# One core, a four-layer graph network: tail tiles one per z tile, norms every fifth step, vectors summed on VectorE, four stores awaited later, one root moved

## What was changed

Six edits:

1. In block 1 the 32 two-column matmuls of `attention_columns` become `attention_products` and are queued behind `project0(1)`.
2. `root(T - 1)` moves behind `turned1(T - 2)` on ScalarE.
3. The fold bias and the mean of h are summed over K on VectorE (`sum_bias`, `mean_terms`, between the attention factors' arguments and their rows), and TensorE multiplies the sum once with a matrix of ones: 2 records for the bias, 4 for the mean. `turn_w2` and `bias_product` go ahead of products 2 and 3, and ScalarE evicts w2 ahead of folds 2 and 3.
4. The stores of the folds are awaited in the block that reads them or reuses their buffers; the end of block 1 no longer waits for the last one, the end of block 2 for none of them. The second fold's buffers are Projection2's xT.
5. Projection2's three finishing tiles go in steps of five tiles; `scalar_rows` comes behind the eviction of its step, elu at step 2, norm at step 4.
6. In block 3 each z tile has one tail tile (`moments(t)`) behind `add_bias(t)` and `turn_x(t + 2)`. SyncE stores a turned tile ahead of the load of the next one; the loads of tiles 2 and 3 come ahead of the last two heads' rows and of w_nb; GpSimd stores z tile k ahead of tail tile k's power.

```diff
@@ Fold
+    def sum_bias(self, dve):
+        nc, terms = self.nc, self.bias_terms
+        dve.wait_ge(self.comb_in, 16 * K)
+        dve.wait_ge(self.bias_in, 32)
+        nc.vector.tensor_scalar(terms, self.comb[:, 0, :], self.bcol[:, 0:1], None, ALU.mult).then_inc(self.bias_summed, 1)
+        for c in range(1, K):
+            dve.wait_ge(self.bias_summed, c)
+            nc.vector.scalar_tensor_tensor(out=terms, in0=self.comb[:, c, :], scalar=self.bcol[:, c:c + 1], in1=terms,
+                                           op0=ALU.mult, op1=ALU.add).then_inc(self.bias_summed, 1)
     def bias_product(self, pe):
-        pe.wait_ge(self.bias_in, 32)
-        pe.wait_ge(self.fold_read, K - 1)
-        for c in range(K):
-            last = self.nc.tensor.matmul(self.banks[K % 2][:], self.bcol[:, c:c + 1].to_broadcast([P, P]), self.comb[:, c, :],
+        pe.wait_ge(self.bias_summed, K)
+        self.nc.tensor.matmul(self.bias_bank[:], self.ones[:], self.bias_terms, start=True,
@@ layer0_block, SyncE
-            F.store_bias(sp)
             for k in range(K):
                 sp.wait_ge(w2_read, k + 1)
                 sp.dma_start(scr["w2t"][:, k, :], w2_out_buf[k]).then_inc(w2_out, 16)
-            F.finish(sp)
+            F.store_bias(sp)
+            for b in range(2):
+                sp.wait_ge(F.fold_out[b], 16 * (2 - b))
+            sp.wait_ge(F.bias_out, 16)
@@ layer0_block, TensorE
             project0(1)
+            attention_products()
             transpose0(2, 2)
...
             F1.tensor(pe, p_rho)
+            turn_w2()
+            F.bias_product(pe)
             F.product(pe, 2)
             F.product(pe, 3)
-            F.bias_product(pe)
-            turn_w2()
-            pe.wait_ge(xsum_ready, 1)
+            pe.wait_ge(mean_summed, K)
             for half, bank in enumerate((p_h, p_h2)):
-                for k in range(K):
-                    last = nc.tensor.matmul(bank[:, 0:D // 2], xsum[:, k:k + 1].to_broadcast([P, P]), w1[half][:, k, :],
+                lo = half * (D // 2 + 2 * H)
+                last = nc.tensor.matmul(bank[:, 0:D // 2], ones[:], mean_terms[:, lo:lo + D // 2], start=True, stop=True)
@@ layer0_block, ScalarE
-                if exists(t + 1):
+                if exists(t + 2):
                     root(t + 1)
                 if t > 0:
                     projected(t - 1)
                 turned1(t)
+                if t == T - 2:
+                    root(T - 1)
...
-            for f in range(1, K):
-                F.folded(act, f)
+            F.folded(act, 1)
...
                 nc.scalar.copy(w2_out_buf[k], p_w2[k % 2][:]).then_inc(w2_read, 1)
+            F.folded(act, 2)
+            F.folded(act, 3)
@@ layer0_block, VectorE
-            F1.vector(dve, p_rho, rho_rows)
+            F1.vector_arguments(dve)
+            F.sum_bias(dve)
+            (mean_terms: four steps of the same kind, 520 wide)
+            F1.vector_rows(dve, p_rho, rho_rows)
@@ Projection2.scalar (t from 0 to T)
-            n = AT1[-1] + t // 4
-            if n < T and t % 4 == 0:
+            n, step = AT1[-1] + t // 5, t % 5
+            if t == 0:
                 layer1.scalar_rows(act, att, NCH - 1, n)
-            if t > 0:
+            else:
                 act.wait_ge(self.h_done, t)
                 nc.scalar.copy(h[:, t - 1, :, 0:d], ...)
-            if n < T and t % 4 == 1:
+                if n < T and step == 0:
+                    layer1.scalar_rows(act, att, NCH - 1, n)
+            if n < T and step == 2:
                 layer1.scalar_elu(act, n)
-            if n < T and t % 4 == 3:
+            if n < T and step == 4:
                 layer1.scalar_norm(act, n)
@@ attention1_block: SyncE waits for fold0_out behind chunk(0); its end keeps only bias_out and rho_first
-            fold.finish(sp)
+            sp.wait_ge(fold.bias_out, 16)
@@ attention1_block, TensorE
             F2.tensor(pe, acc[1][0])
+            fold.bias_product(pe)
             fold.product(pe, 2)
             fold.product(pe, 3)
-            fold.bias_product(pe)
@@ last_layers_block, SyncE
             for t in range(2):
                 load_blocks(sp, xin[t], x3_blocks[t], z_in[t])
+            for t in range(2):
+                store_xT(t)
+                load_blocks(sp, xin[t], x3_blocks[t + 2], z_in[t])
             for head in (H - 2, H - 1): ...
             sp.dma_start(w_nb[:], scr["fold"][1]).then_inc(w_nb_in, 16)
-            for t in range(2, T + 2): (load tile t, then store turned tile t - 2)
+            for t in range(2, T): (store turned tile t, then load tile t + 2)
@@ last_layers_block, VectorE
-            for k in range(HT): (moments of k; if k % 2 == 0: add_bias(k // 2), turn_x(k // 2 + 2))
-            for t in range(HT // 2 + 1, T):
+            for t in range(T):
                 add_bias(t)
                 if t + 2 < T:
                     turn_x(t + 2)
+                if t < HT:
+                    moments(t)
@@ last_layers_block, GpSimd
             for k in range(HT):
+                store_z(k)
                 pool.wait_ge(tail_var, k + 1)
                 (power)
-                if k % 2 == 1:
-                    store_z(k // 2)
@@ last_layers_block, ScalarE: waits for fold_outs[1] behind scale_head(1, 0, T)
```

More of the change, by code:

```diff
@@ L763, in _ @@
             nc.vector.tensor_copy(padrow[:, T - 1:T], ident[:, P - 1:P])
-            F1.vector(dve, p_rho, rho_rows)
+            F1.vector_arguments(dve)
+            F.sum_bias(dve)
+            dve.wait_ge(xsum_ready, 1)
+            nc.vector.tensor_scalar(mean_terms, w1x[:, 0, :], xsum[:, 0:1], None, ALU.mult).then_inc(mean_summed, 1)
+            for k in range(1, K):
+                dve.wait_ge(mean_summed, k)
+                nc.vector.scalar_tensor_tensor(out=mean_terms, in0=w1x[:, k, :], scalar=xsum[:, k:k + 1], in1=mean_terms,
+                                               op0=ALU.mult, op1=ALU.add).then_inc(mean_summed, 1)
+            F1.vector_rows(dve, p_rho, rho_rows)
             dve.wait_ge(ones_set, 1)
@@ L1064, in _ @@
             chunk(0)
+            for b in range(2):
+                sp.wait_ge(fold0_out[b], 32)
             P2.sync_consts(sp)
@@ L1168, in _, with last_layers_block @@
                 fold.folded(act, f)
[L1171 removed]
+def last_layers_block(nc, out, scr, ident, ones, adjT, h, padrow, degree, shared, F, held, fold_outs):
     H, d = 8, 64
@@ L1396, in add_bias, with moments @@
                 nc.vector.tensor_tensor(zt[t % 2], p_z[t % 2][:], bias, ALU.add).then_inc(z_ready, 1)
-            for k in range(HT):
+            def moments(k):
+                if k == 0:
+                    dve.wait_ge(x_in, 16 * H)
                 dve.wait_ge(tail_normed, k + 1)
@@ L1638, in _ @@
             scale_head(1, 0, T)
+            for b in range(2):
+                act.wait_ge(fold_outs[1][b], 32)
             for u in range(1, U):
@@ L1707, in outer_sem @@
             return ctx.enter_context(nc.semaphore(name))
+        fold_outs = [[outer_sem(f"fold{i}_out{b}") for b in range(2)] for i in range(2)]
         ident, ones = sb("ident", [P, P]), sb("ones", [P, P])
```

91 lines of the change are left out of this document (51 added, 40 removed).

## The program it belongs to

```
layer 0: relu(x @ w_self.T + (adj @ x[:,0])[:,None] * sum(w_neigh, 1))
layer 1: graph attention, 4 heads of 128: elu(softmax(mask(lrelu(si + sj))) @ h),  h = x @ W
layer 2: graph attention, 8 heads of 64, W_lin and attn_w, no activation
layer 3: relu(concat(x @ W_self + b_self, (adj @ x / deg) @ W_nb + b_nb) @ W_comb + b_comb)
```

## Baseline

| | before |
|---|---|
| median of three runs | 2368.72 us |
| the profiled execution | 2370.78 us |
| its span | 2369.0 us |
| TensorE (PE) busy | 2306.8 us, 97% |
| VectorE (DVE) busy | 1808.0 us, 76% |
| ScalarE (ACT) busy | 771.7 us, 33% |
| GpSimd (POOL) busy | 180.9 us, 8% |
| mean granted TensorE clock | 0.994 of 2.4 GHz |

### Profiler output for the unedited kernel

One profiled execution on the slowest core, in us unless ns is written; L12 is line 12 of the kernel. 1 busy time (PEld: TensorE's weight loads), 2 busy tenths in 40 slices (PEclk: granted clock), 3 DMA queues, 4 the chain that ended last, 5 costly groups with the idle time before them and its releaser, 6 DMA issues.

```text
span 2369.0 us, 42178 instructions
## 1 busy us (share of the span) xinstructions
PE 2306.8 (97%) x17985; PEld 1460.2 (62%) x17985; DVE 1808.0 (76%) x2229; ACT 771.7 (33%) x1879; POOL 180.9 (8%) x219
## 2 busy tenths in 40 slices
PE   8998999999999999899999999999999899999998
PEld 6665799999999993333333333333333344687786
DVE  6998488989899988699999999999999732122323
ACT  5676501222222333203333311333422201233333
POOL 0001000000000000000000000222210210000000
PEclk9999999999999999999999999999999999999999
DMA  9999310110101125403444444466554882111221
GB/s 272 339 328 289 101 33 22 34 38 31 41 28 38 46 54 92 120 16 81 95 94 95 94 90 112 95 145 141 121 126 79 222 221 77 48 54 54 85 76 62
DMA packets 261838, 248.12 MB, mean 105 GB/s; under 512 B 194144, under 2 KB 196632, under 8 KB 261267
## 3 DMA queue, kind: packets, MB, share of 16 engines
q1 hardware_dynamic: 221155, 151.31, 23.0%
q0 software_dynamic: 14672, 68.17, 13.6%
q10 hardware_dynamic: 25824, 25.96, 3.5%
HBM read 135.06 MB, written 48.13 MB: 77 GB/s over the span
## 4 chain that ended last, share of the span: by engine, by line
PE 40%; DVE 9%; DMA 4%; issue 2%; ACT 1%; SPq 0%; POOL 0%; DVEq 0%; POOLq 0%; ACTq 0%; PEldq 0%
PE a_acc L1479 22%; PE a_acc L1518 9%; DVE a_wgt L1371 6%; PE a_acc L1505 4%; DMA a_w_nb<-a_wgt 3%; PE a_pz L1518 3%; PE a_pz L1492 2%; ACT a_wgt L1598 1%; DVE a_turned L1351 1%; PE a_acc L1473 0%; DMA x3T<-a_rho_b 0%; DVE a_st L1404 0%; DVE a_wgt L1401 0%; DMA l_zres<-z 0%; SPq L92 0%
## 5 line engine op out<-in xcount | busy, mean ns | idle before, releaser
L1479 PE MATMUL a_acc<-a_wgt,hbuf 128*32 128x416 f32 x9384 | 831.5, 513 | 9.8 <-DVE a_wgt L1371 8.4
L1479 PEld LDWEIGHTS a_acc<-a_wgt,hbuf 128*32 128x32 f32 x9384 | 299.2, 110 | 539.4 <-issue 454.4
L1123 PE MATMUL a_acc<-hbuf,a_wgt 128*128 128x129 f32 x5408 | 604.2, 275 | 2.0 <-DVE a_wgt L1090 2.0
L1123 PEld LDWEIGHTS a_acc<-hbuf,a_wgt 128*128 128x128 f32 x5408 | 604.0, 192 | 2.4 <-DVE a_wgt L1090 2.4
L1090 DVE SCALAR_TENSOR_TENSOR a_wgt<-shared,f_factors,adjT 128x512 f32<-128x512 f32 (+1 forms) x728 | 504.9, 710 | 59.0 <-PE a_acc L1123 4.8
L1371 DVE SCALAR_TENSOR_TENSOR a_wgt<-shared,f_factors,adjT 128x1664 f32<-128x1664 f32 x208 | 393.6, 1941 | 18.5 <-ACT a_wgt L1598 7.5
L1371 DVE SCALAR_TENSOR_TENSOR a_wgt<-a_rho_b,f_factors,adjT 128x1664 f32<-128x1664 f32 x208 | 391.9, 1940 | 10.9 <-ACT a_wgt L1598 4.1
L1518 PE MATMUL a_acc<-l_parts,l_cols 128*128 128x512 f32 x1040 | 255.1, 394 | 4.6 <-DVE shared L1433 1.7
L1518 PEld LDWEIGHTS a_acc<-l_parts,l_cols 128*128 128x128 f32 x1040 | 194.4, 188 | 53.6 <-issue 4.1
L1598 ACT ACTIVATE a_wgt<-a_wgt,f_factors 128x1664 f32<-128x1664 f32 x60 | 101.1, 1685 | 332.7 <-DVE a_wgt L1371 178.5
L1685 ACT CAST l_cols<-adjT 128x512 fp32r<-128x512 uint8 (+1 forms) x208 | 112.2, 541 | 205.7 <-PE a_acc L1518 107.0
(11 more groups left out here) (200 smaller groups left out, 1718.9 us busy)
## 6 DMA issues: line engine op xcount, KB each, us to landing
a_w_nb<-a_wgt POOLq DMA_DIRECT2D x60, 832.0 KB, 6.7
shared<-in_adj_dram SPq DMA_DIRECT2D x25, 556.0 KB
l_rest<-in_adj_dram SPq DMA_DIRECT2D x25, 556.0 KB
l_rest<-in_adj_dram SPq DMA_DIRECT2D x25, 551.5 KB
x<-l_x POOLq DMA_DIRECT2D x26, 256.0 KB, 5.3
a_xin<-x ACTq DMA_DIRECT2D x26, 256.0 KB, 2.7
x<-a_xin ACTq DMA_DIRECT2D x26, 256.0 KB, 2.0
p_xin<-x SPq DMA_DIRECT2D x104, 64.0 KB, 2.5
```

The lines of the kernel that those rows point to most:

```text
L1123: last = nc.tensor.matmul(bank[m][:, (i - i0) * (d + 1):(i - i0 + 1) * (d + 1)], wgt[n % W][:, i * P:(i + 1) * P], h[:, j, head, :], start ...
L1479: last = nc.tensor.matmul(acc[u % 2][k][32 * g:32 * g + 32, :].rearrange("p (t c) -> p t c", c=32), weights[k], streams[:, :, 32 * g:32 * ...
```

## Measured

The kernel now needs 1.2% less time.

The changed kernel takes 2339.9 us in the median of four runs (2337.1 to 2345.6), the kernel before 2369.6 (2368.3 to 2373.2): a ratio of 0.9875, 95% interval 0.9853 to 0.9898. The forecast was 2335.8, in a range of 2328 to 2349. The profiled execution took 2338.57 us (span 2336.8, against 2369.0 before), 32.2 less in the span; forecast were 32.9. That these two agree so well is partly chance, as the stages show.

What follows compares the result with a forecast made beforehand. TensorE was taken as busy 97% of the span, leaving gains at six seams. 4.3 + 4.6 + 4.6 + 6.3 + 4.5 + 8.6 = 32.9 us off 2370.78 gave 2337.9 profiled, 2335.8 median; range 2328 to 2349.

Steps and rivals of the forecast that it cites:

- A: Start of layer 0: small matmuls queued behind project0(1) let VectorE read earlier; gain 4.3 us, bounds 2.5 and 5.3.
- the lower bound of 2.5: Start of layer 0: gain of only 2.5 us if tile 2's product runs at the lower clock or DMAs take it back.
- B: End of layer 0: moving the last root starts tile 24's product earlier; gain 4.6 us, bounds 3.2 and 4.9.
- If the clock stays up: End of layer 0: condition for 1.4 us more, tile 24's product taking less than its earlier 5.23 us.
- C: First fold: fewer bias and mean records on TensorE, sums covered on VectorE; gain 4.6 us, bounds 3.5 and 5.2.
- D: Projection2: an eviction between norm and rows, five tiles per finishing tile; gain 6.3 us, bounds 4 and 7.2.
- E: Second fold: fewer bias records, placed ahead of product 2, next block begins earlier; gain 4.5 us, bounds 3.3 and 4.9.
- the bias store issued behind it: near 996.5 to 997.2: Second fold: SyncE ends then, after the broadcast of rho2, issued at 991.6 and landed after 4.5 us.
- F: Z projection: one tail tile per z tile, VectorE no longer the bound; gain 8.6 us, bounds 5.5 and 11.5.
- The rival of 4.05 per tile: Z projection: DMAs full at share 0.95, 13 tiles at 4.05 us each; gain only 2.0, median 2342.4; chance 0.20.
- the DMA rival: Z projection: DMAs bind the tail, gain only 2.0 us, median 2342.4, or 2349 with others short; chance 0.20.

Runs made afterwards that it cites:

- u11: Changed kernel with bias and mean summed on TensorE again in both folds, new queue order kept; ratio 0.9904 to the kernel before, folds 28.9 and 22.4 us.
- v12: v9 with the second fold's bias store issued ahead of the broadcast of rho2; ratio 0.9862 to the kernel before, second fold 19.8 us.
- u4: Changed kernel with two tail tiles per z tile again on VectorE and GpSimd, SyncE's new order kept; ratio 0.9901 to the kernel before, z stage 103.3 us.
- v6: Changed kernel plus filler (matmuls whose results nobody reads) in TensorE's idle stretches from layer 0's end to attention 1's start; median 2340.8 us, ratio 0.9883.
- c0: The changed kernel run once more without any edit; median 2341.1 us, ratio 0.9891 to the kernel before.
- u1: Changed kernel with the 32 small matmuls again ahead of tile 1's second product; ratio 0.9899 to the kernel before, start of layer 0 20.8 us.
- u2: Changed kernel with the last root again before tile 23's evictions and tile 24's turn; ratio 0.9888 to the kernel before, end of layer 0 15.5 us.
- u3: Changed kernel with four steps per finishing tile in Projection2 again, norm and rows ahead of the eviction; ratio 0.9893 to the kernel before, stage 97.6 us.
- w8: Changed kernel with each of the tail's 13 x3 stores issued a second time into a scratch; ratio 0.9905 to the kernel before, z stage 101.7 us.
- v9: Changed kernel with the last two heads' rows issued ahead of the loads of tiles 2 and 3; median 2335.1 us, ratio 0.9855, z stage 93.8 us.

## Looking back

### Why the prediction was right, step by step

**A, start of layer 0: 4.3 forecast, 4.9 to 5.3 or 4.4 to 4.6 measured.** The chain (L733 near 31 without a wait, load near 35.5) came as written. The reason for taking 4.3 and not 5.3 was that ScalarE still needs the small products. It didn't show in the first profile, where the load moved by the whole 5.3. The six kernels at 4.4 have the other case that the prediction put into its lower bound, tile 2's product at the lower clock. It took some 1 us off the upper bound, where the lower bound of 2.5 had allowed for 2.8.

**B, the last root: 4.6 forecast, 5.0 or 3.4 measured.** The idleness of about 2 us was right. "If the clock stays up" was the right condition and had no chance of its own: it fell in five of ten. The first comparison drew the better side.

**Between A and B,** the loop of layer 0 gave 3.0 us that no step had. With the DMAs at a share of 1.09 from 23 to 228 us it moves by 4 us between executions of the same code. Its 188.1 before and 185.2 after are two draws (thirteen kernels have a mean of 186.4; whether the change gives the loop 1.7 us itself is open), and this lifts the comparison of the two profiles. There the six parts gave 30.0 us, the loop 3.0 and the rest 0.9, and attention 1 took 1.6 back: 32.2 comes near 32.9 by luck.

**C, first fold: 4.6 forecast, 4.6 measured,** in every kernel that has its queues unchanged. VectorE's first weights came 23.0 us after the fold's turn (233.39 to 256.42) and the cover held by 0.80 us.

**The step that was missing** stands behind C: TensorE falls to the lower clock at the start of attention 1 (at most 1.5 us into it), at a cost of 1.6 us, in 8 of 11 kernels without filler. The prediction put the clock's risk at A, B, D and the z projection, and none at this place. It isn't the change's doing by its shape: u11 has the kernel before's 16 records of the mean there and fell as well. Whether the kernel before is as often low at this place isn't known, for it has one profile. The Trainium skill, TensorE: Matmul & The Clock Gate, Part 1: The HAM clock gate, says of a kernel's start that the point at which the clock changes varies between runs of the same kernel. These profiles show the same in the middle of one: 607.0 and 605.4 us from the same instructions.

**D, Projection2: 6.3 forecast, 5.0 in the first profile, 5.9 in the mean of twelve** (90.9; forecast 90 to 91). No row has 8.8 us for two tiles. The stalls were undersized: in the changed kernel TensorE lost 2.6 us over its pace of 3.43, not 1.3, in small stops ahead of tile 16, the longest of 0.46 us. VectorE's one long wait was for tile 2's load (3.3 us); that the lead lost there made the stops isn't shown.

**E, second fold: 4.5 forecast, 3.6 in the first profile, 3.7 in the mean.** ScalarE ended 19.3 us after the turn, exactly as forecast (975.35 less 956.05). The step that was mis-sized is "the bias store issued behind it: near 996.5 to 997.2": it was priced as landing with the broadcast after 4.5 us. The broadcast took 5.5 and the store 6.0, and the next block began 0.9 later than ScalarE would have allowed (975.35 and 0.4 for the change of blocks, as in u11, against SyncE's first issue at 976.65); v12 gets 0.8 of it back.

**F, the tail: 8.6 forecast, 6.5 measured,** 6.3 in the mean of seven. VectorE is freed, as u4 shows. Start: 2 us forecast, 2.6 measured (12.93 us for three tiles that take 10.29). The rows landed 9.8 us after the stage began, inside the forecast 8.8 to 10.3. Pace: 3.76 per tile from 1835.09 to 1872.69, not 3.65, which is 3.3 us over TensorE's pace in ten tiles. Of these 1.0 us are waits for turns whose loads were late (0.87 and 0.17), and 1.7 go to the clock, which fell here too (0.95 in the window above), behind the 2.37 us of idleness at the start, as it had in the kernel before from 1857.6 to 1861.1. But the clock doesn't set the stage's length: of the seven kernels with this order the changed one, u11 and v6 fell there and took 95.6, 95.7 and 96.3, and c0, u1, u2 and u3 didn't and took 94.5, 97.9, 95.2 and 95.2.

The rival of 4.05 per tile is out, for the DMAs run at 1.02 there and 282 GB/s. The Trainium skill, DMA: Bandwidth & Descriptors, section Issuing engines are not separate DMA queues, says that DMAs from all issuing engines run on the same 16 engines; w8 agrees, whose copies go out from ScalarE and make the loads of SyncE land 0.7 us later. By share and time the DMAs' work is 91.8 us in the changed kernel's 95.6. That is close, but no hard floor, since the share goes over 1.00. Nor was the forecast's 8.6 out of reach: v9, with the rows first, took 93.8, which is 8.3 less than before.

**The sum.** Means by stage: 4.8 + 4.2 + 4.6 + 5.9 + 3.7 + 6.3 is 29.5, less 1.2 for the clock in attention 1 (8 of 11 times 1.6) is 28.3. The medians say 29.7 and, in c0, 29.3. The forecast's 32.9 was 4.6 too high: 2.3 in F, 0.8 in E, 0.4 each in B and D, 1.2 in the unforeseen clock, less 0.5 in A. The range held, though the parts fell short nearly everywhere. A slip in it had no effect: the DMA rival with all other parts at their lower bounds is 18.5 by the prediction's numbers, so 2350.2, not 2349.

### What to carry to other kernels

Cost a seam by what is queued on each engine, then ask what lands last there: here a small store behind a large transfer landed with it. Before a stage's pace is forecast, multiply the DMAs' share by its length: here 13 more stores moved that product by what they cost alone (8.9 us). Add up the issues on the issuing queue as well: the prediction didn't, and SyncE's took 0.90 of the ten tiles beside the tail. Compare by stage and with several profiles of the same code, since one pair of profiles here held 3 us of luck in a loop and 1.6 of bad luck in a clock.
